# The last group of a delta-rule stage, and the routing beside it, in an order of their own inside one last iteration

### What is the reference?

```python
x = L0_attn_a_hidden_states                                  # (8, 1024, 128)
x = x + delta(layernorm(x))
x = x + ffn(layernorm(x))
x = x + recurrence(layernorm(x))
x = x + ffn(layernorm(x))

def step(S, xs):                                             # delta: one chunk after the other
    qc, kc, vc, bc = xs
    kb = kc * bc[:, None]
    A = jnp.tril(kb @ kc.T, -1)
    U = solve_triangular(eye + A, vc * bc[:, None] - kb @ S, lower=True)
    o = qc @ S + jnp.tril(qc @ kc.T) @ U
    return (S + kc.T @ U, o)
...
rms = o * jax.lax.rsqrt(jnp.mean(o * o, axis=-1, keepdims=True) + NORM_EPS)
out = rms * norm_w * (g * jax.nn.sigmoid(g))
return out.reshape(B, L, H * dvh) @ Wo

logits = xf @ router_w.T                                     # ffn: two of eight experts a token
topk_probs, topk_idx = jax.lax.top_k(jax.nn.softmax(logits, axis=-1), 2)
```

### What was edited?

Group 7 gets its own slots, and iteration 8 is gone. `last(g)` is 1 for group 7, and `routed(g)` is 0 for groups 0 to 5, 1 for group 6, and 2 for group 7; each picks one of the tuples.

- The four chunks of group 7 stand at slots 2, 6, 10 and 14 instead of 2, 11, 24 and 29, their sum `C_O` 3 slots behind the start instead of 6, and its late u and w at slots 0, 3 and 2, 6.
- Both halves of `post(7)` stand in iteration 7, on PE in a bank of their own (`out_bank`: 6 instead of 5), so that they need not wait for the route of group 6, which uses bank 5. Half 0 is squared at slot 10, half 1 at slot 18.
- The route of group 6 starts at slot 10 as before, but its rows stand at 17, logits at 20, the choice at 24, weights at 28, places at 29, and its 16 sends at slots 32 to 39 instead of 26 to 32.
- Group 7's variances and power stand at slots 30 and 31 of the same iteration.
- `early_table` stands in iteration 6, slot 37, instead of iteration 7, slot 11.

The instructions are the same, with the same operands except for the bank of the outputs. Some waits follow the new order (the transposes of w allow one more pending output, the second product waits for one more copied w).

```diff
-        C_AT = (2, 11, 24, 29)
+        UW = ((35, 38), (9, 18), (0, 3))
+        WT = ((36, 41), (11, 22), (2, 6))
+        C_AT = ((2, 11, 24, 29), (2, 6, 10, 14))
...
-        C_O = 6
-        P_POW = (27, 0)
-        R_VAR = 10
-        R_SEND = (26, 27, 31, 30)
+        C_O = (6, 3)
+        P_POW = ((27, 0), (11, 19))
+        R_VAR = (10, 10, 30)
+        R_SEND = ((26, 27, 31, 30), (32, 34, 36, 38))
+        EARLY_TABLE = 37
...
+        def out_bank(g):
+            return BK_B if last(g) else BK_P
...
             def stage_r(g, t):
-                if t == R_RSTD:
+                if t == R_RSTD[routed(g)]:
                     route_power(g)
+                if last(g):
+                    return
                 for n in range(BPB):
-                    if t == R_SEND[n // 2] + n % 2:
+                    if t == R_SEND[routed(g)][n // 2] + n % 2:
                         send(g, n)
...
-            for i in range(-3, B + 1):
-                for t in range(SLOTS if i < B else R_Y):
+            for i in range(-3, B):
+                for t in range(SLOTS):
                     if 0 <= i - 1 < B:
                         post(i - 1, 1, t)
                         stage_r(i - 1, t)
                     if 0 <= i < B:
                         post(i, 0, t)
+                    if last(i):
+                        post(i, 1, t)
+                        stage_r(i, t)
...
                 if t == P_T[last(g)][half]:
-                    pe.wait_ge(s("moe_slot"), g if half == 0 else max(g - 1, 0))
+                    if last(g):
+                        pe.wait_ge(s("d_uw"), NCK)
+                    else:
+                        pe.wait_ge(s("moe_slot"), g if half == 0 else max(g - 1, 0))
                     pe.wait_ge(s("d_og"), g * GPB + half + 1)
                     pe.wait_ge(s("d_x"), g * GPB + half)
```

More of the change, by code:

```diff
@@ L620, in post @@
             def post(g, half, t):
-                if t == P_POW[half]:
+                if t == P_POW[last(g)][half]:
                     pool.wait_ge(s("d_oss"), g * GPB + half + 1)
@@ L868, in post @@
                 o4 = o[:, g % 2, blocks, :]
-                if t == P_SS[half]:
+                if t == P_SS[last(g)][half]:
                     ve.wait_ge(s("d_osq"), g * GPB + half + 1)
@@ L1344, in post @@
                     act.activation(osq[:, :, :], o[:, g % 2, half * GB:(half + 1) * GB, :], ACT.Square).then_inc(s("d_osq"), 1)
-                if t == P_T[half]:
+                if t == P_T[last(g)][half]:
                     act.wait_ge(s("d_oT"), g * GPB + half + 1)
-                    act.copy(oT[:, :], ps[:, BK_P, :]).then_inc(s("d_oTs"), 1)
+                    act.copy(oT[:, :], ps[:, out_bank(g), :]).then_inc(s("d_oTs"), 1)
             def route_rows(g):
@@ L1610, in apply @@
                     at = g * CG + c
-                    if t == UW[late][k]:
+                    order = late * (1 + last(g))
+                    if t == UW[order][k]:
                         pe.wait_ge(s("d_R"), g + 1)
@@ L1632, in stage_c @@
                 for c in range(CG):
-                    chunk(g, c, t - C_AT[c])
+                    chunk(g, c, t - C_AT[last(g)][c])
             def chunk(g, c, k):
@@ L1719, in stage_r @@
             def stage_r(g, t):
-                if t == R_T:
+                if last(g):
+                    return
+                if t == R_T[routed(g)]:
                     route_turn(g)
-                if t == R_LG:
+                if t == R_LG[routed(g)]:
                     route_logits(g)
-                if t == R_RANK:
+                if t == R_RANK[routed(g)]:
                     route_ranks(g)
-            for i in range(-3, B + 1):
-                for t in range(SLOTS if i < B else R_Y):
+            for i in range(-3, B):
+                for t in range(SLOTS):
                     if 0 <= i < B:
```

99 lines of the change are left out of this document (54 added, 45 removed).

### Where does the old version spend its time?

The page is one execution under the profiler, slowest core; times in us unless marked ns, Lnnn a source line. Parts: engine busy times, 40 slices in busy tenths (PEclk is TensorE's granted clock), DMA queues, the critical chain, the costliest instruction groups (busy, mean ns, idle before and its releaser), DMA issues.

```text
span 1406.8 us, 33043 instructions
## 1 busy us (share of the span) xinstructions
PE 995.6 (71%) x11963; PEld 732.4 (52%) x11963; DVE 1098.6 (78%) x3207; ACT 717.9 (51%) x1534; POOL 787.7 (56%) x670
## 2 busy tenths in 40 slices
PE   4547768668686656399999973665554599999960
PEld 1224455545554445278888861332232478788850
DVE  1188899999999875379888864798988689788845
ACT  2444354452533212077777753765655277777740
POOL 3232256666565552627777661148777747777660
PEclk9768769586785555599999995677676699999985
DMA  5010101111111103138788843012111559788839
GB/s 136 23 45 26 47 26 58 37 47 48 58 59 38 49 28 151 51 133 286 265 280 271 293 138 120 30 49 100 39 38 37 202 181 291 246 292 279 292 103 351
DMA packets 78624, 184.32 MB, mean 131 GB/s; under 512 B 16735, under 2 KB 44826, under 8 KB 68224
## 3 DMA queue, kind: packets, MB, share of 16 engines
q1 hardware_dynamic: 51280, 142.04, 30.3%
q0 software_dynamic: 17280, 35.70, 7.3%
q10 hardware_dynamic: 9904, 4.49, 1.2%
HBM read 131.20 MB, written 52.79 MB: 131 GB/s over the span
## 4 chain that ended last, share of the span: by engine, by line
DVE 28%; PE 27%; POOL 18%; issue 13%; ACT 7%; DMA 6%; SPq 1%; POOLq 0%; DVEq 0%; ACTq 0%
POOL xs L633 7%; POOL res L671 6%; PE ps L1565 5%; DMA res<-orow,idt 3%; POOL rn L616 2%; DVE prod L798 2%; PE ps L1773 2%; PE ps L1774 2%; PE ps L1775 2%; DVE t_p L802 2%; PE ps L1787 2%; PE ps L1785 2%; PE ps L1786 2%; ACT ysc L1247 1%; DVE r_stats L720 1%
## 5 line engine op out<-in xcount | busy, mean ns | idle before, releaser
L671 POOL DMA_INDIRECT res<-orow,idt x284 | 292.1, 1028 | 145.7 <-issue 79.5
L633 POOL DMA_INDIRECT xs<-ysc,slot_u x256 | 283.2, 1106 | 160.2 <-DVE slot_u L941 87.7
L1105 DVE TENSOR_TENSOR hidl<-hidf,hidh 128x512 fp32r<-128x512 f32 (+1 forms) x320 | 198.6, 635 | 21.2 <-ACT hidh L1427 15.4
L1425 ACT ACTIVATE hidf<-ps,wb 128x512 f32<-128x512 f32 (+1 forms) x320 | 198.7, 656 | 4.1 <-PE ps L1775 3.3
L1773 PE MATMUL ps<-yTh,wb 128*128 128x512 f32 (+1 forms) x320 | 126.3, 395 | 0.0
L1785 PE MATMUL ps<-hidh,wb 128*128 128x512 f32 (+1 forms) x320 | 124.6, 389 | 0.0
L1775 PE MATMUL ps<-yTh,wb 128*128 128x512 f32 (+1 forms) x320 | 119.2, 372 | 0.0
L1774 PE MATMUL ps<-yTl,wb 128*128 128x512 f32 (+1 forms) x320 | 119.2, 372 | 0.0
L1787 PE MATMUL ps<-hidh,wb 128*128 128x512 f32 (+1 forms) x320 | 117.9, 368 | 0.0
L1786 PE MATMUL ps<-hidl,wb 128*128 128x512 f32 (+1 forms) x320 | 117.5, 367 | 0.0
L605 POOL TENSOR_TENSOR rstd<-rstd,neg_half 128x8 f32<-128x8 f32 x16 | 27.3, 1709 | 149.4 <-DVE rstd L727 149.3
(11 more groups left out here) (265 smaller groups left out, 2565.1 us busy)
## 6 DMA issues: line engine op xcount, KB each, us to landing
wb<-wblob SPq DMA_DIRECT2D x80, 1032.0 KB, 5.8
xt<-xs SPq DMA_DIRECT2D x62, 288.0 KB
wblob<-hl SPq DMA_DIRECT2D x16, 512.0 KB
fin<-res SPq DMA_DIRECT2D x14, 512.0 KB, 10.4
hidf<-res SPq DMA_DIRECT2D x10, 512.0 KB, 4.1
res<-orow,idt POOLq DMA_INDIRECT x284
xs<-ysc,slot_u POOLq DMA_INDIRECT x256
rs<-res SPq DMA_DIRECT2D x8, 512.0 KB, 4.4
```

What stands on the lines that cost most here:

```text
L633: pool.indirect_dma_start(xs[:, :], bass.IndirectOffsetOnAxis(slot_u[:, g % 2, k, n:n + 1], 0), ysc[:, g % 2, n, :], None).then_inc(s(f"mo ...
L671: pool.indirect_dma_start(res[m][:, :], bass.IndirectOffsetOnAxis(idt[:, t % IR, j:j + 1], 0), orow[:, t % OR, j, :], None, bounds_check=2 ...
L1105: ve.tensor_tensor(hidl[:, t % 2, c, 0:n], hidf[:, t % 2, c, 0:n], hidh[:, t % 2, c, 0:n].bitcast(F32), ALU.subtract)\
L1425: ins = act.activation(hidf[:, t % 2, c, 0:n], ps[:, c, 0:n], ACT.Gelu_apprx_tanh, bias=b_col)
```

### What were the times without the change?

| | us |
|---|---|
| median of 3 runs | 1410.99 |
| lowest and highest of them | 1409.87, 1417.46 |
| time of the profiled execution | 1409.89 |
| its span on the core | 1406.8 |
| iteration 7 and 8 of the delta stage | about 525 to 595 of the span |
| first expert stage | about 596 to 847 of the span |

### Did it help?

Run time went down by 1.1%.

The changed kernel takes 1395.3 us (median of 4 runs, 1392.07 to 1397.75), the kernel before beside it 1410.65 (4 runs). The ratio is 0.989, with a 95% interval of 0.987 to 0.991: 1.1% or 15.4 us faster. The forecast was 1389, with bounds of 1387 to 1394 for its walk and a range of 1380 to 1398. So direction and range held, but the time lies above the 1394 that the walk allowed itself, and three tenths of the forecast's 21.9 us are missing. The profiled execution took 1395.43 us, with a span of 1393.5.

What follows compares the result with a forecast made beforehand. Bound: the delta stage's closing chain, where pows wait behind GpSimd sends and late chunks behind group 6's route. Sends (20.2 us) leaving plus chunks 16 us earlier, less the route, give 21.9: 1410.99 - 21.9 = 1389, range 1380 to 1398.

Steps and rivals of the forecast that it cites:

- What bounds the kernel: End of delta stage: some 18 us lost to a pow behind sends, plus late chunks 2 and 3; loads hold nothing.
- The mechanism's sizes: Gain of 21.9 us: sends, about 20.2 us, leave the path, plus chunks 16 us earlier, less the route.
- Entry: Table moves behind the residual at 524.92; chunk 0's `vp` comes 1.9 us later, group 6's second-half pow does not move.
- Chunks: Group 7's chunks on PE and DVE: `vp` at 531.25, 537.95, 543.4 and 549.75, the last against 565.59 before.
- First loads: SP loads for the first expert tiles start about 17 us earlier; nobody waits for them either way.
- Outputs and route: Group 7's output halves and group 6's route: logits end at 562.9, residual at 567.5, first expert work about 574.0.
- Sends: All 16 on GpSimd behind group 7's power, 575.3 to 595.6; cover before the first put 1 us, cost zero.
- The sum: 1409.89 - 21.9 = 1388.0 us for the profiled execution, 1389 for the median, gain carried undiminished to the end.
- A faster TensorE: Rival: denser PE work gets the high clock, 7 us in all, time 1382; chance 0.12.
- The interlocks eat half: Rival: PE's mixed queue costs 2.5 us more at each of four points, gain 12, time 1399; chance 0.09.
- Slow sends: Rival: GpSimd's sends beside busy DVE take 49.9 us instead of 20.2, time 1414 and above; chance 0.03.
- The loads or something else decide: Rival: the first expert tile waits for its data, so the time stays 1411; chance 0.04.

Runs made afterwards that it cites:

- the table alone: Kernel before, with only the early table moved to iteration 6, slot 37: 1412.73 us against 1413.51, ratio 1.000.
- the sends alone: Kernel before, with only group 6's 16 sends moved behind group 7's power: 1405.96 us, ratio 0.995.
- the repeat: The changed kernel run once more, unedited: 1394.77 us against 1412.43, ratio 0.986.
- the kernel with the table back: Changed kernel with the early table back at iteration 7, slot 11: 1394.29 us, ratio 0.988.
- the first run with loads held back: Changed kernel, table early, SyncE waiting for the last chunk's subtraction before its first load: 1387.9 us, ratio 0.983.
- The two kernels with the first tile ahead of the route: Changed kernel, loads waiting for the last chunk, VectorE's first expert work before group 6's weights and places: 1386.45 us; with group 7's late u also moved, 1388.88; both 0.981.

### Why was the prediction right, and where it fell short?

**What bounds the kernel.** Right. With the sends behind the pows and the chunks ahead of the route, `yTl` came 18.7 us earlier relative to the common zero. The loads were not what held the expert stage before, as said: the table alone, with its loads 17 us earlier, gives nothing.

**The mechanism's sizes.** The opening of the prediction put some 18 us on the pow behind the sends. As a loss on its own that is too much: the sends alone give 5.7 us at `yTl`, since the halves then wait for late chunks. The step by step walk had this right, because it moved both. "The mechanism is the sends, about 16 x 1.26 = 20.2 us, that leave the path" reads as a share that the runs do not bear out: the two losses overlap, and the larger part of the gain appears only when both are gone.

**Entry.** Right: `vp` 0 at 6.16 against 6.33, the table at 532.40 to 532.58 for a residual at 527.30, and the pow of group 6 where it was.

**Chunks.** The step that failed. I let TensorE take its instructions as fast as it could run them, with "a stall of about 1 us" in the bounds. One stall of 5.1 us stood in chunk 0, `vp` 1 came 3.9 us late against the walk, and little behind it made this good (3.2 us at `yTl`). 2.4 us of it are there without any load in flight; the loads add the other 2.7.

**First loads.** "SP loads about 17 us earlier. Nobody waits for them either way." The first sentence is right (533.70 for 548.77 in the earlier trace rows, a residual that is 2.4 us later included: 17.5). The second looked only at who needs the loads, not at whom they displace. This is the second half of the same failure, and holding them back gave it back at `yTl`.

**Outputs and route.** Right: the halves follow without surplus. The logits took 3.58 us at the low clock, released by ACT, and the transposes of the second half followed without idle time. From x(7,1) to `yTl` 6.77 us passed where I had 7.2. With the gap removed the walk is too long, not too short: 49.1 against 46.13. So the two errors work against each other, and part of why the forecast came so near is luck. The same holds for the last chunk's `vp` with the loads held back, 24.98 for 24.8, with 2.38 us of gap still in it.

**Sends.** Right: 16 of them from 581.26 to 602.3, 0.95 to 1.42 us each, 21.1 us against 20.2, and the first put waited 1.41 us for its row, so the cover of about 1 held in this execution, and the later wait of 3.26 us is still there, as in the earlier trace rows. In the repeat the first put started 0.31 us behind the last send, with no wait for its row (`yTl` to `orow` was shorter there), so the cover is as thin as the forecast had it.

**The sum.** For the profiled execution I said 21.9 us. 3.2 are missing at `yTl` by the gap (net of what the walk overstated). 1.4 more went between `yTl` and `orow` (22.66 us for 21.27), and 2.4 because this execution came to the common zero later than that of before: 21.9 - 3.2 - 1.4 - 2.4 = 14.9, which is the difference of the first `orow` rows, 617.16 and 602.25. From there it was carried almost unchanged: 15.3 at the end of the first expert stage, 13.3 at the end of the span, 15.4 by the medians. Only the first term is the change's own. The entry and the clock are scatter, and the repeat, which had 21.05 us between `yTl` and `orow`, gives 17.7 by its medians.

**The rivals.** "A faster TensorE" did not come: 3.58 us for the logits. "The interlocks eat half" (1399) lies no farther from the measured 1395.3 than the forecast does, but its cause did not come: 3 to 4 us were lost in the stage where it had 10, at a stop for which no queue waited on a neighbour. "Slow sends" did not come; the greatest of the block is 1.42 us, 1.72 with the 0.30 behind it, where 2.91 for each of the 16, with the 0.30 in it, was the deciding point. The rule of the Trainium skill named there ("SBUF — State Buffer", section "SBUF: two separate sides") would have made the sends the limit beside a busy VectorE. In the 22 us from `yTl` on VectorE was busy for 12.7 us and the median send took 0.96 us, so this trace doesn't show the starving. "The loads or something else decide" did not come either, though the loads did matter, on the other side.

**What stays open.** That the 2.4 us without loads come from a packet that TensorE uses up faster than the next one arrives rests on packet times and counts, not on a run that spaces the matmuls out. That moving 64 matmuls away removes the gap fits it, but would fit something in the fetch's own order too. The packets of the rest of the kernel were not searched for similar stops. The new order of chunks without the sends' move was not measured.

### What carries over to other kernels?

A transfer that is moved earlier can have a price even if nobody waits for it: look at what else uses the DMA engines at its new time, the instruction fetch of an engine in a dense stretch of small instructions included. In a gap marked "issue" in the middle of one operation's matmuls, read the DMA view for a packet on the instruction queue; if one moves 2 to 3 us before the engine goes on, hold the transfers back or thin out the stream there. And two losses that overlap are not a sum: test each alone before giving one of them the gain.

### What did the runs show of the hardware?

- TensorE went on 2.3 to 2.7 us behind the moving of a 16 KB packet of its instructions, at one place in seven traces of five kernels (2.2 to 2.9 us with the smaller stop ahead of it), whether DMA was quiet or at 0.94. Without loads the packet moved at most 0.6 us before the stop, beside the loads of the first tiles 2.8 to 2.9 us after it.
- 127 small matmuls (32x32 to 32x64) with their 127 weight loads, about one such packet, were run through in 1.63 us; a packet's instructions were ready 3.6 to 4.8 us after TensorE had entered those ahead of it (five traces without loads in flight).
- The first stretch behind the same code differs in its clock from execution to execution. In the second 11 us behind `yTl` it was 1.00 in before, the repeat, the kernel with the table back and the first run with loads held back, and `yTl` to `orow` took 21.27, 21.05, 21.35 and 21.04 us. It was 0.84 in after and in four others, with 22.42 to 22.66 us, and 0.69 with the sends alone, with 23.83. So 1.1 to 2.8 us of a comparison of single executions can be this. (The two kernels with the first tile ahead of the route have another order there and are left out.)
- The common code ahead of iteration 7 ended 7 us apart (524.9 to 531.8) in executions of the same instructions.
- A pow on GpSimd of 128x4 elements takes 1.18 us (18.93 for 16 in a chain), of 128x8 1.64, of 128x16 2.9 to 3.3 (4.2 once in each of four traces).
